# Expert blocks written out with constant waits, one 32-number expert load per batch, routing ahead of the shared addition, down weights issued by SyncE

## The diff under test

In `route`, ACT takes the tanh of the next group ahead of the shared expert's activations, and DVE does a group's shared addition after the next group's `routing`. In `experts`, the helper `loop` and the hardware loop are gone: every engine's Python loop runs over all 320 blocks, all waits are on constants, all DRAM addresses are constants. ACT and PE each have 32 registers and load 32 expert numbers in one go at the start of each batch (PE at the block's second matmul). The 16 DMAs of the down weights, 4 experts each, leave ACT's start: SyncE issues one after each of the first 16 loads of two blocks' rows. DVE, GpSimd and SyncE do the same work as before otherwise.

```diff
@@ route, scalar
                 if g + 1 < N_G:
                     copies(g + 1)
+                    sigmoids(g + 1)
                 shared(g)
-                if g + 1 < N_G:
-                    sigmoids(g + 1)
@@ route, vector
                 routing(g)
+                if g > 0:
+                    shared(g - 1)
                 slots(g)
                 order(g)
-                shared(g)
+            shared(N_G - 1)
@@ experts
-        def loop(eng, step, head=None):
-            for i in range(E_R):
-                step(i, i, None)
-            for b in range(2):
...
-            with eng.Fori(2, B) as b:
-                if head:
-                    head(b)
-                for u in range(BODY):
-                    step(b * BODY + E_R + u, u, b)
@@ experts, sync
+            for i in range(0, BLOCKS, XC):
+                load(i)
+                e = i // XC * CHUNK
+                if e < E_R:
+                    sp.dma_start(down[:, e:e + CHUNK], ins["down_w"][e:e + CHUNK].rearrange("e p n -> p e n")
+                                 ).then_inc(down_loaded[e // CHUNK], 16)
+                if i % YC == 0 and i >= 3 * YC:
+                    store(i - 3 * YC)
...
@@ experts, scalar
-            for e in range(0, E_R, CHUNK):
-                act.dma_start(down[:, e:e + CHUNK], ins["down_w"][e:e + CHUNK].rearrange("e p n -> p e n")
-                              ).then_inc(down_loaded[e // CHUNK], 16)
-            sets = [[act.alloc_register(f"expert_{s}_{k}") for k in range(8)] for s in range(2)]
-            def fetch(n, first, size, s):
-                act.load(sets[s][0:size], kept.table[0:1, bass.ds(first, size)])
-                for k in range(size):
-                    chosen[n + k] = act.snap(sets[s][k], min_val=0, max_val=E_R - 1)
...
-                    if u % 8 == 0:
-                        fetch(u, b * BODY + 2 + u, 8, u // 8 % 2)
+            experts_now = [act.alloc_register(f"expert_{k}") for k in range(BODY)]
+            for i in range(BLOCKS):
+                if i >= E_R:
+                    u = (i - E_R) % BODY
+                    if u == 0:
+                        act.load(experts_now, kept.table[0:1, 2 + i - E_R:2 + i - E_R + BODY])
+                        chosen = [act.snap(r, min_val=0, max_val=E_R - 1) for r in experts_now]
...
@@ experts, tensor
-                if b is not None and u % 8 == 7:
-                    g = u // 8 + 1
-                    fetch(g * 8, b * BODY + g * 8, 8 if u < BODY - 1 else 1, g % 2)
...
+            def back(i):
+                if i < E_R:
...
+                else:
+                    u = (i - E_R) % BODY
+                    if u == 0:
+                        pe.load(experts_now, kept.table[0:1, 2 + i - E_R:2 + i - E_R + BODY])
+                        chosen = [pe.snap(r, min_val=0, max_val=E_R - 1) for r in experts_now]
+                    w = down[:, bass.ds(chosen[u], 1)].rearrange("p a n -> p (a n)")
                 pe.wait_ge(s_g, i + 1)
```

More of the change, by code:

```diff
@@ L1114, in experts, with batch_of @@
         added, out_stored, asked = sem("added"), sem("out_stored"), sem("asked")
-        def loop(eng, step, head=None):
-            for i in range(E_R):
-                step(i, i, None)
-            for b in range(2):
-                if head:
-                    head(b)
-                for u in range(BODY):
-                    step(E_R + b * BODY + u, u, b)
-            with eng.Fori(2, B) as b:
-                if head:
-                    head(b)
-                for u in range(BODY):
-                    step(b * BODY + E_R + u, u, b)
[L1131 to L1137, removed]
+        def batch_of(i):
+            return (i - E_R) // BODY if i >= E_R else None
         block = ctx.enter_context(nc.Block())
@@ L1142, in _, with load @@
         def _(sp):
-            def load(i, u):
-                if later(i, XR):
+            def load(i):
+                if i >= XR:
                     sp.wait_ge(s_turn, i - XR + XC)
[L1146 to L1150, removed]
+                sp.dma_start(xs[:, i % XR:i % XR + XC],
+                             xs_dram[i * P:(i + XC) * P, :].rearrange("(a p) n -> p a n", p=P)
+                             ).then_inc(x_loaded[i % XR // XC], 16)
@@ L1151, in store @@
+            def store(i):
                 for parity in range(2):
-                    sp.wait_ge(s_y[parity], turn_of(u, b, 2) + YC // 2)
-                sp.dma_start(y_dram[bass.ds(i * P, YC * P), :].rearrange("(a p) n -> p a n", p=P),
-                             y[:, u % YR:u % YR + YC]).then_inc(y_stored[u % YR // YC], 16)
+                    sp.wait_ge(s_y[parity], (i + YC) // 2)
+                sp.dma_start(y_dram[i * P:(i + YC) * P, :].rearrange("(a p) n -> p a n", p=P),
+                             y[:, i % YR:i % YR + YC]).then_inc(y_stored[i % YR // YC], 16)
@@ L1156, in finish @@
             def finish(b):
                 sp.wait_ge(added, (b + 1) * BODY)
[L1158 to L1166, removed]
+                sp.dma_start(out[b].rearrange("(t p) c -> p t c", p=P), pers.x1[:, b * GT:(b + 1) * GT]
+                             ).then_inc(out_stored, 16)
@@ new lines, in _ @@
+            for i in range(0, BLOCKS, XC):
[6 more added lines that the diff above has]
+                    store(i - 3 * YC)
+                b = batch_of(i)
+                if b is not None and b >= 2 and (i - E_R) % BODY == LAG + 12:
@@ L1167, in step @@
                     finish(b - 2)
-            loop(sp, step)
             for i in range(BLOCKS - 3 * YC, BLOCKS, YC):
-                store(i, i, None)
+                store(i)
             finish(B - 2)
@@ L1177, in _, with keep @@
         def _(act):
-            for e in range(0, E_R, CHUNK):
-                act.dma_start(down[:, e:e + CHUNK], ins["down_w"][e:e + CHUNK].rearrange("e p n -> p e n")
-                              ).then_inc(down_loaded[e // CHUNK], 16)
-            sets = [[act.alloc_register(f"expert_{s}_{k}") for k in range(8)] for s in range(2)]
-            chosen = {}
-            def fetch(n, first, size, s):
-                act.load(sets[s][0:size], kept.table[0:1, bass.ds(first, size)])
-                for k in range(size):
-                    chosen[n + k] = act.snap(sets[s][k], min_val=0, max_val=E_R - 1)
-            def keep(i, u, b):
-                act.wait_ge(s_dn, i + 1)
[L1192 to L1197, removed]
-                    if u % 8 == 0:
-                        fetch(u, b * BODY + 2 + u, 8, u // 8 % 2)
-                    if later(i, E_R + 4):
+            experts_now = [act.alloc_register(f"expert_{k}") for k in range(BODY)]
+            chosen = []
+            def keep(i):
+                act.wait_ge(s_dn, i + 1)
+                if i >= YR:
+                    act.wait_ge(y_stored[i % YR // YC], i // YR * 16)
+                act.activation(y[:, i % YR], ps_y[:, i % 2, 0:D], ACT.Copy).then_inc(s_y[0], 1)
+            for i in range(BLOCKS):
[4 more added lines that the diff above has]
+                        chosen = [act.snap(r, min_val=0, max_val=E_R - 1) for r in experts_now]
+                    if i >= E_R + 4:
                         act.wait_ge(s_up, i - 3)
@@ L1204, in step, with project @@
                 act.wait_ge(s_turn, i + 1)
-                if later(i, 2):
+                if i >= 2:
                     act.wait_ge(s_up, i - 1)
[L1207 to L1212, removed]
+                act.activation(x_t[:, i % 2], ps_x[:, i % 2, 0:D], ACT.Copy).then_inc(s_xt, 1)
+                if i >= 3 and i % 2:
+                    keep(i - 3)
+            keep(BLOCKS - 2)
         @block.tensor
         def _(pe):
[L1216 to L1224, removed]
+            experts_now = [pe.alloc_register(f"expert_{k}") for k in range(BODY)]
+            chosen = []
+            def project(i):
                 pe.wait_ge(s_xt, i + 1)
-                if n is not None:
+                if i >= E_R:
                     pe.wait_ge(s_now, i - E_R + 1)
-                if later(i, 2):
+                if i >= 2:
                     pe.wait_ge(s_relu, i - 1)
@@ L1231, in project @@
                     part = slice(c * P, (c + 1) * P)
-                    mm = pe.matmul(ps_h[:, u % 2, 0:P], up[:, i, part] if n is None else now_up[:, u % 4, part],
-                                   x_t[:, u % 2, part], start=(c == 0), stop=(c == C2 - 1))
+                    mm = pe.matmul(ps_h[:, i % 2, 0:P], up[:, i, part] if i < E_R else now_up[:, i % 4, part],
+                                   x_t[:, i % 2, part], start=(c == 0), stop=(c == C2 - 1))
                 mm.then_inc(s_up, 1)
-            def back(i, u, b, n):
-                pe.wait_ge(s_g, i + 1)
[L1238 to L1244, removed]
@@ L1246, in head @@
-            def head(b):
-                fetch(0, b * BODY, 8, 0)
-            def step(i, u, b):
-                if b is not None and u % 8 == 7:
-                    g = u // 8 + 1
```

(67 more changed lines are left out.)

## What the kernel has to compute

```python
x = x + tanh(g_xattn) * cross_attention(layernorm(x), ctx)      # 8 x 512 tokens of 256, untouched by the change
h = layernorm(x).reshape(4096, 256)
scores = sigmoid(h @ router_w.T); sfc = scores + bias            # 64 experts in 8 groups of 8
keep the 4 groups with the best top-2 sums; take the best 8 experts of them
tw = scores[taken] / sum * 2.5
routed = sum over the 8 taken experts e of  tw[e] * (relu(h @ up_w[e])**2 @ down_w[e])
shared = relu(h @ shared_up_w)**2 @ shared_down_w
x = x + tanh(g_ffn) * (routed + shared)
```

## The kernel as it stood

| what | before |
|---|---|
| time, median of 3 runs | 2950.85 us (2950.64 to 2951.25) |
| profiled execution: its own time / its span | 2951.5 / 2949.7 us |
| granted TensorE clock, mean | 0.923 |
| PE / DVE / ACT / POOL busy, whole span | 84% / 72% / 38% / 65% |
| 2200 to 2250 us (routing): PE, DVE, ACT, POOL busy; DMA share | 36.66, 37.39, 8.16, 38.19 of 50 us; 0.25 |
| 2400 to 2450 us (first 64 blocks): the same | 49.17, 30.11, 21.21, 0.00 of 50 us; 0.70 |
| 2700 to 2750 us (loop): the same; GB/s | 40.68, 33.98, 23.51, 27.13 of 50 us; 0.75; 230 |

### One profiled run, no edit

How to read it: one execution, slowest core, us unless ns; L and a number is a source line. 1 busy time by engine, 2 the same in 40 slices (tenths; PEclk the granted TensorE clock), 3 DMA queues, 4 the chain that set the end, 5 groups by cost and what they waited for, 6 DMA issues and landing times. The chain is left out here.

```text
span 2949.7 us, 50240 instructions
## 1 busy us (share of the span) xinstructions
PE 2481.5 (84%) x13430; PEld 1511.2 (51%) x13431; DVE 2129.9 (72%) x4937; ACT 1130.9 (38%) x2592; POOL 1926.2 (65%) x2523
## 2 busy tenths in 40 slices
PE   4999999999999999999999999965666068887871
PEld 2555555555555555555555555534444057666661
DVE  5787878787778787778787878777777135666664
ACT  3444444444444444444444444421112024544540
POOL 3786877687678677677677868745777700455556
PEclk9999999999999999999999999976777589999995
DMA  7211121112121112121212111132222286777774
GB/s 248 70 50 66 46 69 57 59 46 69 46 69 48 67 46 69 46 69 46 69 46 69 49 67 46 60 90 97 102 102 100 100 253 190 226 240 238 243 245 133
DMA packets 209178, 299.00 MB, mean 101 GB/s; under 512 B 20897, under 2 KB 178530, under 8 KB 208866
## 3 DMA queue, kind: packets, MB, share of 16 engines
q1 hardware_dynamic: 172578, 222.56, 22.9%
q0 software_dynamic: 24576, 67.14, 6.8%
q10 hardware_dynamic: 11968, 8.66, 1.0%
HBM read 170.37 MB, written 127.93 MB: 101 GB/s over the span
## 5 line engine op out<-in xcount | busy, mean ns | idle before, releaser
L457 ACT ACTIVATE e<-scores 128x1024 f32<-128x1024 f32 x520 | 533.5, 1026 | 923.7 <-PE scores L363 923.7
L528 POOL TENSOR_SCALAR e<-e 128x1024 f32<-128x1024 f32 x520 | 698.2, 1343 | 49.0 <-ACT e L457 5.6
L623 DVE TENSOR_TENSOR e_sum<-e_sum,e 128x1024 f32<-128x1024 f32 x391 | 593.8, 1519 | 2.4 <-POOL e L528 2.3
L403 PE MATMUL ps_o<-e,v 128*64 128x512 f32 x2088 | 564.9, 620 | 0.4 <-POOL e L528 0.4
L363 PE MATMUL scores<-q_t,k_t 64*128 64x512 f32 x3120 | 505.0, 428 | 25.6 <-ACT affine L442 9.3
L375 PE MATMUL ps_kv<-w,ctx_t 128*128 128x256 f32 x3072 | 507.7, 302 | 6.0 <-DVE ctx_t L573 6.0
L375 PEld LDWEIGHTS ps_kv<-w,ctx_t 128*128 128x128 f32 x3072 | 401.4, 191 | 195.9 <-issue 182.3
L1321 POOL DMA_INDIRECT land<-results_in_blocks,index x256 | 244.0, 953 | 343.5 <-DMA results_in_blocks<-y_rows 165.3
L363 PEld LDWEIGHTS scores<-q_t,k_t 64*128 64x128 f32 x3120 | 258.5, 186 | 404.8 <-issue 246.7
L522 POOL TENSOR_TENSOR k_rot<-rope_c,rope_s 128x64 f32<-128x64 f32 x513 | 163.5, 319 | 375.2 <-ACT e L457 373.7
L797 POOL DMA_INDIRECT rows_in_blocks<-f_x_nat,index x256 | 255.3, 997 | 100.1 <-issue 77.7
(11 more groups left out here) (171 smaller groups left out, 3433.2 us busy)
## 6 DMA issues: line engine op xcount, KB each, us to landing
w<-w_pairs SPq DMA_DIRECT2D x65, 768.0 KB, 4.4
rows_in_blocks<-nothing SPq DMA_DIRECT2D x64, 640.0 KB, 4.7
x_nat<-rows_in_blocks SPq DMA_DIRECT2D x160, 256.0 KB, 4.1
results_in_blocks<-y_rows SPq DMA_DIRECT2D x80, 512.0 KB, 3.7
wo<-in_L_xattn_Wo SPq DMA_DIRECT2D x66, 128.0 KB, 4.1
x_nat<-in_ctx SPq DMA_DIRECT2D x64, 128.0 KB, 3.7
down_all<-in_L_ffn_down_w ACTq DMA_DIRECT2D x16, 512.0 KB, 9.0
w_pairs<-w_split SPq DMA_DIRECT2D x8, 768.0 KB, 7.1
```

The source lines that it names most:

```text
L403: mm = pe.matmul(ps_o[hh * DH:(hh + 1) * DH, :], v[:, buf, tile, hh * DH:(hh + 1) * DH], e[:, tile % 4, hh * N:(hh + 1) * N], start=(tile ...
L457: act.activation(e[:, c % 4], scores[:, c % 2], ACT.Exp, scale=SCALE).then_inc(s_exp, 1)
L528: pool.tensor_scalar(e[:, c % 4], e[:, c % 4], EXP_HI, EXP_LO, ALU.min, ALU.max).then_inc(s_clip, 1)
L623: dve.tensor_tensor(total, e[:, 0] if c == 2 else total, e[:, tile % 4], ALU.add).then_inc(s_sum, 1)
```

## A guess before measuring

It took GpSimd to bound routing, ACT's 16 issues the start of the blocks, and the fetch of expert numbers the batches. Gains 10 + 45 + 2 = 57 us gave 2894 us; it predicted 2892 us, 2862 to 2925 us.

## On the chip

Run time went up by 1.4%.

The changed kernel takes 2992.28 us (2990.1 to 2993.73, 6 runs) against 2950.77 us (2950.2 to 2951.78, 6 runs) before: ratio 1.014, 95% interval 1.0127 to 1.0153. It is 1.4% slower, where 2% faster was forecast. The profiled execution took 2992.81 us, its span 2991.0 us.

The account below looks back on a forecast made before the run.

Parts of the forecast that it names:

- Routing, counted as zero: Routing stage: GpSimd's scatters set the end and never wait for the reordered engines, so the gain is zero.
- The start of the blocks, 10 us: Start of the blocks: SyncE's issuing frees ACT, but the 8.4 MB share its queue; 10 us of 19 gained.
- The larger load, 6 us per batch: Batches: the larger load of expert numbers costs 6 us, on ACT and then on PE.
- the strongest way to the other side: Batches, rival: load proportional to its numbers, 11 us each on ACT and PE in series; about 2990 us; slower 0.06.
- The loop, 6 x 7.5 us: Looped batches: some 56 us each falls to 48.5 with constant waits and one load; 45 us gained.
- The rest of the sum: Batches: 32 x 1.33 = 42.5 us of blocks plus 6 us for the larger load, 48.5 us.
- One small term: The two written-out batches: 2 us or so gained.

## Review

### Why the prediction was wrong

The change made the kernel slower because each batch now waits for two loads of 32 expert numbers that begin two entries past a multiple of 8 in their table, 8.28 us on ACT (median) and then 8.47 us on PE, one after the other. The forecast had 6 us for both together. With nothing else moved than the table to the start of its row, the loads fell to 3.24 and 2.14 us and the kernel from 2992.3 to 2892.6 us, 1.9% faster than before. With the old loads of eight in the new program it took 2935.5 us; that is 57 us less than with the loads of 32.

- **Routing, counted as zero: right.** 255 of GpSimd's 256 scatters wait for nothing but their own issue; these waits, 77.7 us in all, stand in both traces, and the last scatter starts at 2355.54 us before and 2356.45 us after. Reordering the engines that feed it changed nothing.
- **The start of the blocks, 10 us: right in kind, slightly small.** ACT's first copy came 18.5 us earlier, the first fetch of a batch 12.3 us earlier. Down weights, row loads and stores now share the queue, and the stretch from 2362 to 2450 us moved 283 GB/s against 249 GB/s for 2362 to 2455 us before. The kernel before with this part alone gained 12 us (2939.8 against 2951.8 us).
- **The larger load, 6 us per batch for ACT and PE together: the step that failed.** The two loads take 8.28 + 8.47 = 16.75 us. The size was guessed without the durations of the loads, although the trace of before had them: 3.06 us for 8 numbers on ACT and 0.59 us for 8 on PE. That pair, for the same count from the same table, was the warning: PE's slices began at multiples of 8 entries and ACT's did not, and the change put PE's with ACT's. (The engine differs too: with aligned slices ACT's 32 still took 1.1 us longer than PE's.) The Trainium skill, "DMA: Bandwidth & Descriptors", section "Latency and other measured facts", gives about 0.6 us as the floor of a `tensor_load`; PE's 0.59 us before agrees. Measured on PE were 0.26 us per number for the shifted slices (8.47 us / 32) and 0.07 us for the aligned ones (2.14 us / 32), so one price per number does not hold.
- **That ACT's and PE's loads come in series: foreseen, as the strongest way to the other side.** It was priced in proportion to the numbers, at 11 us each, 64 us per batch and about 2990 us; measured were 8.3 and 8.5 us, 59 to 61 us per batch and 2992.3 us. That the totals agree is luck: with batches of 64 us, and the first two (47.1 and 48.9 us before) counted as well as the six later ones, its own prices come to some 3020 us. With PE's load moved to the time of ACT's, each as long as before, the kernel took 2929.2 us. It was given 6 chances in 100, which was too little for a cost that nothing in the prediction had sized. Before, PE fetched one block ahead of use, in 0.59 us, so only ACT's fetch was ever seen.
- **The loop, 6 x 7.5 us: wrong about where the time went.** The prediction read that eight blocks take 14.32 us in the loop and 11.87 us written out, with the blocks between fetches equally fast, and expected constant waits and one load to remove the difference. Constant waits alone removed nothing that counts: written out with the same loads of eight, batches 2 to 7 (the third to the eighth) took 53 to 56 us again. The blocks between fetches were not equally fast either. In batches 2 to 7 TensorE's granted clock falls after many of the fetches, which it does in neither of the first two, batches 0 and 1, although batch 1 already has the gathers of batch 0. The three rows are the kernel before: batch 1, batch 3, and in batch 3 the blocks just after a fetch (start:end us, length, busy us of PE, PEld, DVE, ACT, POOL, granted clock, DMA share, GB/s):

```profile
2513.00:2560.00 47.00, 38.66 (x250) 31.59 (x248) 29.63 (x95) 26.07 (x80) 20.89 (x22) 1.00 0.75 229
...
2616.00:2670.00 54.00, 44.02 (x255) 36.37 (x255) 35.79 (x110) 25.95 (x80) 28.82 (x31) 0.91 0.76 234
...
2644.60:2648.40 3.80, 3.80 (x15) 3.36 (x16) 1.52 (x5) 1.60 (x6) 0.94 (x1) 0.55 0.34 121
```

  A mean of 0.91 between 1.00 and 0.50 puts some 10 of the 54 us at half clock, which costs at most 5 us (an estimate from that row). Besides, one ACT fetch in each of these batches took 4.4 to 4.8 us, where the others took about 3. How the 6 to 8 us divide was not separated by a run, and why batches 0 and 1 keep the clock is open.
- **The rest of the sum: about right.** The forecast batch was 42.5 us of blocks and 6 us of loads. With all loads after the first batch's left out, batches took 39.4 to 42.6 us. With 16.75 us in place of 6 the sum is 59.3 us, and 59.1 to 60.8 us were measured; that it fits so well is partly luck, since blocks priced a little high made up for the clock, which was not priced. With the loads aligned, 3.24 + 2.14 = 5.4 us stood where the forecast had 6, batches took 46.1 to 49.5 us against 48.5, and the kernel 2892.6 us against the 2894 us of the sum. So what the forecast describes is the aligned kernel. One small term has the wrong sign by the forecast's own figures: the first two batches at 48.5 us would have lost 2 us against 4 x 11.87 us, not gained 2.

### What to carry to other kernels

Before loads of numbers into registers are merged, look up each load's own duration in the trace and compare slices that begin in different places; a load on the path is worth aligning before it is worth merging. Where two engines that feed each other both need such a load, put the two at the same time. Two things were not tried here: aligning ACT's loads of eight in the kernel before, and asking for the loads of 32 ahead of use. And when a hardware loop looks slow beside its written-out head, check what else differs in it, the granted clock among other things, before the loop is blamed.

### What the runs showed of the hardware that was not expected

- A load of 32 four-byte numbers from SBUF into PE's registers took 8.47 us from a slice that begins 2 entries past a multiple of 32 and 2.14 us from one that begins at a multiple of 32. How fine the alignment must be was not tried; PE's loads of 8 from multiples of 8 took 0.59 us, and loads of 2 from multiples of 32 took 0.53 to 0.55 us.
- After the stalls of the changed kernel TensorE came back at half its clock. Its clock is 0.50 (1.2 GHz) already in the few blocks between ACT's load and PE's, and again for some 5 us after PE's load, then 1.00 (2.4 GHz). The same four `ps_hid` matmuls take 0.85 and then 0.45 us in the chain (columns as in the windows above):

```profile
2699.80:2703.80 4.00, 3.35 (x12) 2.77 (x12) 1.54 (x6) 1.80 (x6) 0.95 (x1) 0.50 0.01 2
...
2709.90:2715.00 5.10, 5.08 (x19) 4.41 (x20) 1.36 (x5) 1.65 (x5) 0.94 (x1) 0.54 0.19 51
...
2715.00:2724.00 9.00, 8.55 (x57) 7.18 (x56) 7.97 (x26) 5.92 (x18) 5.67 (x6) 1.00 0.75 222
```

  A stall so costs more than its length: taking the loads out of the seven later batches gave back 19.9 us per batch, where the two loads are 17 us. Half of the 3.35 and 5.08 us that TensorE works in the two slow rows is 4.2 us, an estimate of what the lower clock costs a batch.
- With the expert numbers loaded once and used for every batch, a batch took about 40 us with TensorE busy for 97% of the time at full clock and the DMA share at 1.00 (326 GB/s); the chain there was TensorE's matmuls, so the next limit of this stage is TensorE, with the DMA engines full beside it.
